# Output layers feature-major and a second 2x2 level in the layers with 4096 inputs

### What does this kernel compute?

```python
xn = layernorm(x)                               # x: (8192, 2048)
# branch 1
x1, z = split(xn @ W_in.T)                      # W_in (8192, 2048)
y  = (x1 @ conv_w.T) * D * silu(z)              # conv_w (4096, 4096)
a  = y @ W_out.T                                # W_out (2048, 4096)
# branch 2
h  = relu(xn @ W1.T + b1)                       # W1 (4096, 2048)
h  = relu(h @ W2.T + b2)                        # W2 (4096, 4096)
f  = h @ W3.T + b3                              # W3 (2048, 4096)
out = x + a + f
```

### What was edited?

The layers with 4096 inputs, the output layers now among them, go by pairs of groups, and products 5, 2 and 1 of most pairs get the second 2x2 level: seven inner products of 8 matmuls with 256 columns in place of two products of 16 matmuls with 512. The first pair of a layer stays plain, for products 5 and 2 also the second one. Of the four inner token sums of each of these products, one takes the place of a quarter of its form in SBUF; the other three are made once in each layer, stored to DRAM, and read back for every later pair through a ring of four buffers. Weight sums overwrite a raw block; the inner weight sums go to one set of four buffers. The weight blocks are loaded singly into twelve slots. The output layers are now feature-major, as the others are, with weights stationary and 512 token columns moving; x is handed in transposed as well, and the output is transposed on the host.

```diff
-def nth(q):
-    return q - Q0 + 1
+def nested(m, q):
+    if q <= Q1:
+        return q >= Q0
+    since = q - max(f for f in QFIRST if f <= q)
+    return m in DEEP and since >= (1 if m == 1 else 2)
...
             def inner(q, m, j, bank, lo, start=False):
-                w = w_inner(m, j)
-                for k in range(4):
+                w, x = w_inner(q, m, j), x_inner(q, m, j)
+                n = KTILES[layer(2 * q)] // 2
+                for k in range(n):
...
+            for q in range(G16 // 2, QL + 1):
+                g0, g1, N = 2 * q, 2 * q + 1, q + 1
...
+                if nested(1, q):
+                    inner_a(q, 1)
+                    product_4(g1)
+                    inner_b(q, 1)
+                    product_6(g0)
+                    inner_c(q, 1)
...
+                        product_7(g0)
+                        inner_d(q, 1)
...
+                elif nested(5, N):
+                    inner_a(N, 5)
+                    product_6(g1)
+                    inner_b(N, 5)
+                    product_7(g1)
+                    inner_a(N, 2)
+                    inner_c(N, 5)
+                    inner_b(N, 2)
+                    product_3(2 * N)
+                    inner_d(N, 5)
+                    inner_c(N, 2)
+                    product_3(2 * N + 1)
+                    inner_d(N, 2)
+                    product_4(2 * N)
...
+            def sum_6(g):
+                used(2, g // 2)
+                e.wait_ge(s_w[1], done(g))
+                e.tensor_tensor(blk(g, 2), blk(g, 2), blk(g, 0), ALU.subtract).then_inc(s_w[6], 1)
...
+                out, t2 = x_inner_sum(q, m, i), x_inner_sum(q, m, 2)
+                a, b = {2: (b22, b12), 3: (t2, b11), 4: (b21, t2)}[i]
+                e.tensor_tensor(out, a, b, ALU.subtract).then_inc(s_xt[m], 1)
...
+                    xn = nested(5, N)
+                    new = xn and made(UNO[(N, 5, 2)])
+                    if x1:
+                        for i in (2, 3, 4):
+                            inner_sum(q, 1, i)
+                    sum_6(g0)
+                    sum_7(g0)
+                    gate_21(g0)
+                    sum_5(n0)
+                    if new:
+                        token_sum(N, 5, 1)
+                    if x1:
+                        inner_12(q, 1)
+                    gate_21(g1)
+                    sum_5(n1)
+                    if new:
+                        token_sum(N, 5, 2)
+                        token_sum(N, 5, 3)
...
+                    if new:
+                        token_sum(N, 2, 1)
+                        token_sum(N, 2, 2)
+                    sum_6(g1)
...
+            def store_sum(n):
+                q, m, i = USES[n]
+                e.wait_ge(s_xt[m], x_count(m, q, i))
+                e.dma_start(ts_at(m, i), q_buf(n)).then_inc(s_ts[n % 4], 16)
+
+            def refill(k):
+                n = k + 4
...
+                e.dma_start(q_buf(n), ts_at(m, i)).then_inc(s_q[n % 4], 16)
...
+                if N <= QL:
+                    e.wait_ge(s_m[7], done(g0))
+                    load_block(2 * N + 1, 3)
...
             def out(g, b, src):
...
+                elif kind == "out":
+                    col = 97 + half * 8 + g - BASE[6]
+                    t = e.activation(dst, src, AF.Identity, bias=sCN[:, col:col + 1], scale=1.0)
...
-    out = np.concatenate([np.asarray(r["OUT"]) for r in res.results], axis=0)
+    out = np.concatenate([np.asarray(r["OUT"]).T for r in res.results], axis=0)
```

More of the change, by code:

```diff
@@ L21 @@
 NPAIR = 16
[L22 to L29, removed]
+WNAME = ["WX", "WZ", "W1", "WC", "W2", "WO", "W3"]
+KTILES = [8, 8, 8, 16, 16, 16, 16]
+PAIRS = [16, 16, 16, 16, 16, 8, 8]
+BASE = [0, 16, 32, 48, 64, 80, 88]
+KIND = ["copy", "silu", "relu", "gate", "relu", "out", "out"]
 DST = ["X1S", "ZS", "H1S", "GS", "H2S"]
 SRC = {3: "X1S", 4: "H1S", 5: "GS", 6: "H2S"}
-NG = len(WNAME) * NPAIR
+NG = sum(PAIRS)
 L = NG - 1
-G16 = 3 * NPAIR
+G16 = BASE[3]
+GO = BASE[5]
 BLK = {"11": 0, "22": 1, "12": 2, "21": 3}
@@ L119 @@
 SCRATCH = {5: 6, 1: 6, 2: 7}
-def nth(q):
-    return q - Q0 + 1
+def nested(m, q):
[3 more added lines that the diff above has]
+    return m in DEEP and since >= (1 if m == 1 else 2)
+NTH = {m: {} for m in INNER}
+PLAIN = {m: {} for m in INNER}
+for _m in INNER:
+    _n = _p = 0
+    for _q in range(1, QL + 1):
+        if nested(_m, _q):
+            _n += 1
+            NTH[_m][_q] = _n
+        else:
+            for _g in (2 * _q, 2 * _q + 1):
+                _p += 1
+                PLAIN[_m][_g] = _p
@@ new lines, in nth, with plain @@
+def nth(m, q):
+    return NTH[m][q]
+def plain(m, g):
+    return PLAIN[m][g]
+WSLOT = {}
+for _q in range(G16 // 2, QL + 1):
+    _a, _b = 2 * _q, 2 * _q + 1
+    if _q == G16 // 2:
+        _new = dict(zip([(_a, 0), (_a, 1), (_b, 0), (_b, 1), (_a, 2), (_a, 3), (_b, 2), (_b, 3)], range(8)))
+    else:
+        if _q == G16 // 2 + 1:
+            _new = dict(zip([(_a, 0), (_a, 1), (_b, 0), (_b, 1)], range(8, 12)))
+        else:
+            _new = {(_a, 0): WSLOT[(_b - 4, 2)], (_a, 1): WSLOT[(_a - 4, 0)],
+                    (_b, 0): WSLOT[(_b - 4, 0)], (_b, 1): WSLOT[(_b - 4, 1)]}
+        _new.update({(_a, 2): WSLOT[(_a - 2, 3)], (_a, 3): WSLOT[(_b - 2, 3)],
+                     (_b, 2): WSLOT[(_a - 2, 2)], (_b, 3): WSLOT[(_a - 2, 1)]})
+    WSLOT.update(_new)
@@ new lines @@
+WLOAD = {}
+_n = [G16 // 6] * 12
+for _q in range(G16 // 2, QL + 1):
+    for _i in (0, 1, 2, 3):
+        for _g in (2 * _q, 2 * _q + 1):
+            _n[WSLOT[(_g, _i)]] += 1
+            WLOAD[(_g, _i)] = _n[WSLOT[(_g, _i)]]
+USES = []
+for _q in range(G16 // 2, QL + 1):
+    if nested(1, _q):
+        USES += [(_q, 1, 2), (_q, 1, 3), (_q, 1, 4)]
+    if _q < QL and nested(5, _q + 1):
+        USES += [(_q + 1, 5, 2), (_q + 1, 5, 3), (_q + 1, 2, 2), (_q + 1, 5, 4), (_q + 1, 2, 3), (_q + 1, 2, 4)]
@@ new lines, with made, first_use, q_count @@
+UNO = {u: n for n, u in enumerate(USES)}
+def made(n):
+    q, m, i = USES[n]
+    return q - max(f for f in QFIRST if f <= q) == (1 if m == 1 else 2)
+def first_use(m, i, q):
+    return UNO[(max(f for f in QFIRST if f <= q) + (1 if m == 1 else 2), m, i)]
+def q_count(n, kind):
+    return sum(made(k) == kind for k in range(n % 4, n + 1, 4))
+def x_count(m, q, i):
+    if q <= Q1:
+        return i
+    return 4 + 4 * (layer(2 * q) - 3) + i
+def tile_no(g, b):
+    return (g % 2) * 4 + ("12", "21", "22", "11").index(b)
@@ L127, in st_val, with ring_val @@
+def ring_val(g):
+    return 16 * ((g - GO) // 2 + 1)
 def st_val(g):
@@ new lines, in by_k, with x_quarter, x_inner_sum @@
+        def by_k(ap, k):
+            return ap.rearrange("p (k t) -> p k t", k=k)
+        def x_quarter(q, m, kh, th):
+            n = KTILES[layer(2 * q)] // 2
+            return by_k(form(layer(2 * q), m), 2 * n)[:, n * kh:n * kh + n, th * 256:(th + 1) * 256]
+        def x_inner_sum(q, m, i):
+            if q <= Q1:
+                slot, lo = {5: (6, 0), 2: (6, 4096), 1: (3, 4096)}[m]
+                return by_k(f_at(slot, F16, lo + (i - 1) * 1024, 1024), 4)
+            if i == 1:
+                return x_quarter(q, m, 0, 1)
+            return by_k(q_buf(UNO[(q, m, i)]), 8)
@@ L311, in banks, with out_at, whole @@
             return (0, 1, 2) if g % 2 == 0 else (3, 4, 5)
[L313 to L317, removed]
         def act_rows(name, p):
             return dram[name][:, :].rearrange("p (b k t) -> p b k t", b=4, k=16)[:, :, p, :]
[L322 to L333, removed]
+        def out_at(g, b):
+            r0 = (int(b[0]) - 1) * 1024 + (g - BASE[layer(g)]) * 128
+            c0 = (int(b[1]) - 1) * 512
+            return dram["OUT"][r0:r0 + 128, c0:c0 + 512]
+        def whole(e, m, g):
+            if nested(m, g // 2):
+                e.wait_ge((s_ic, s_id)[g % 2][m], nth(m, g // 2))
+            else:
+                e.wait_ge(s_m[m], plain(m, g))
         def sync_program(e):
@@ L372, in sync_program, with load_block @@
                 load_w(g, 1)
[L373 to L385, removed]
+            def load_block(g, i):
+                c0 = ((g - BASE[layer(g)]) * 4 + i) * 2048
+                e.dma_start(blk(g, i), dram[WNAME[layer(g)]][:, c0:c0 + 2048]).then_inc(s_wr[WSLOT[(g, i)]], 16)
@@ L445, in sync_program @@
+            for u, b in enumerate(("22", "11")):
+                e.wait_ge(s_ring[tile_no(L, b)], ring_val(L - 2))
+                e.dma_start(tile(L, b), out_at(L, b)).then_inc(s_res[u], 16)
+            e.wait_ge(s_c22, done(L))
+            e.dma_start(out_at(L, "22"), tile(L, "22")).then_inc(s_end[0], 16)
+            e.wait_ge(s_c11, done(L))
+            e.dma_start(out_at(L, "11"), tile(L, "11")).then_inc(s_end[1], 16)
             for u in range(2):
@@ new lines, in add @@
+            def add(g, b):
+                t = tile_no(g, b)
+                if b in ("12", "21"):
+                    e.wait_ge(s_out[b], done(g) - NPAIR)
+                else:
```

(318 more changed lines are left out.)

862 lines of the change are left out of this document (343 added, 519 removed).

### What did one profiled run look like?

The page is one execution under the profiler, slowest core; times in us unless marked ns, Lnnn a source line. Parts: engine busy times, 40 slices in busy tenths (PEclk is TensorE's granted clock), DMA queues, the critical chain, the costliest instruction groups (busy, mean ns, idle before and its releaser), DMA issues.

```text
span 1770.9 us, 29419 instructions; the slowest of 8 cores (1766.6 to 1770.9 us)
## 1 busy us (share of the span) xinstructions
PE 1737.3 (98%) x10792; PEld 1053.0 (59%) x10792; DVE 1027.0 (58%) x1505; ACT 298.6 (17%) x571; POOL 151.1 (9%) x176
## 2 busy tenths in 40 slices
PE   5899999999999999999999999999999999999999
PEld 3456666666666544444444444444444888888888
DVE  6777777787777874444454743333334733356443
ACT  4222233333343200000000011111111100000000
POOL 0000000000000100000000000000000111112221
PEclk9999999999999999999999999999999999999999
DMA  9445544455455723443336633223336766997653
GB/s 283 131 159 167 160 152 156 165 167 167 137 178 177 259 75 140 143 143 136 106 116 215 237 119 119 88 91 119 119 119 217 223 134 135 210 265 138 116 106 56
DMA packets 64684, 272.00 MB, mean 154 GB/s; under 512 B 6560, under 2 KB 24480, under 8 KB 49056
## 3 DMA queue, kind: packets, MB, share of 16 engines
q1 hardware_dynamic: 31552, 169.88, 29.6%
q0 software_dynamic: 32448, 91.76, 19.4%
q10 hardware_dynamic: 544, 8.47, 1.9%
HBM read 211.37 MB, written 67.11 MB: 157 GB/s over the span
## 4 chain that ended last, share of the span: by engine, by line
PE 95%; DMA 2%; DVE 2%; issue 1%; SPq 0%; ACT 0%; DVEq 0%; ACTq 0%
PE ps L591 61%; PE ps L763 22%; PE ps L628 11%; DMA sW<-X 2%; PE ps L566 1%; DVE sF L817 0%; DVE sW L836 0%; SPq L338 0%; SPq L343 0%; DVE sST L784 0%; DVE sF L859 0%; DVE sF L856 0%; DVE sW L848 0%; DVE sW L845 0%; DVE sW L850 0%
## 5 line engine op out<-in xcount | busy, mean ns | idle before, releaser
L591 PE MATMUL ps<-sF,sW 128*128 128x512 bf16 (+1 forms) x5104 | 1131.9, 380 | 0.7 <-DVE sM L887 0.4
L591 PEld LDWEIGHTS ps<-sF,sW 128*128 128x128 f16 x5104 | 499.1, 98 | 566.8 <-issue 3.6
L836 DVE TENSOR_TENSOR sW<-sW 128x1024 f16<-128x1024 f16 (+1 forms) x390 | 341.5, 905 | 152.0 <-DMA sW<-W 113.9
L763 PE MATMUL ps<-sW,sF 128*128 128x256 f16 x3584 | 391.6, 273 | 0.0
L763 PEld LDWEIGHTS ps<-sW,sF 128*128 128x128 bf16 x3584 | 350.5, 98 | 41.2
L628 PE MATMUL ps<-sF,sW 128*128 128x256 f16 x1848 | 231.5, 273 | 5.8 <-DVE sW L850 5.8
L628 PEld LDWEIGHTS ps<-sF,sW 128*128 128x128 f16 x1848 | 180.8, 98 | 65.4 <-issue 7.5
L1316 ACT ACTIVATE sM<-ps 128x512 f32<-128x512 f32 x78 | 46.5, 596 | 490.8 <-PE ps L591 473.4
L887 DVE TENSOR_TENSOR sM<-ps,sM 128x512 f32<-128x512 f32 x78 | 53.8, 689 | 122.9 <-ACT sM L1316 122.9
L817 DVE TENSOR_TENSOR sF<-sF 128x2048 bf16<-128x2048 bf16 (+1 forms) x86 | 99.4, 1222 | 3.0 <-DMA sF<-H2S 2.0
L526 POOL DMA_DIRECT2D OUT<-sM x62 | 74.1, 1223 | 294.1 <-DVE sM L1164 122.8
(11 more groups left out here) (59 smaller groups left out, 559.8 us busy)
## 6 DMA issues: line engine op xcount, KB each, us to landing
sW<-W SPq DMA_DIRECT2D x48, 1024.0 KB, 9.7
sW<-WC SPq DMA_DIRECT2D x32, 1024.0 KB, 8.0
sW<-WX SPq DMA_DIRECT2D x32, 512.0 KB, 5.7
sW<-WZ SPq DMA_DIRECT2D x32, 512.0 KB, 4.9
sW<-W SPq DMA_DIRECT2D x32, 512.0 KB, 4.9
sW<-WO SPq DMA_DIRECT2D x16, 1024.0 KB, 8.2
OUT<-sM POOLq DMA_DIRECT2D x62, 256.0 KB, 5.5
ZS<-sM POOLq DMA_DIRECT2D x16, 512.0 KB, 5.1
```

Of the source, the lines that this page charges most:

```text
L591: mm = e.matmul(ps[bank][:], w[:, k * 128:(k + 1) * 128], x[:, k * TH:(k + 1) * TH], start=(m in (5, 2, 1) and k == 0), stop=(k == nk - 1) ...
L763: mm = e.matmul(ps[OB[m][u]][:, lo:lo + CW], f[:, k * TH + tp * 128:k * TH + (tp + 1) * 128], w[:, k * CW:(k + 1) * CW], start=(m in (5, 2 ...
L836: e.tensor_tensor(w_at(g, m), raw(g, a), raw(g, b), op).then_inc(s_w[m], 1)
```

### How long did it take before?

| | |
|---|---|
| time, median of 3 | 1770.6 us (1770.28 to 1770.76) |
| the profiled execution: its own time | 1772.44 us |
| its span on the slowest core | 1770.9 us (cores 1766.6 to 1770.9) |
| TensorE busy | 1737.3 us, 98% |
| VectorE busy | 1027.0 us, 58% |
| ScalarE busy | 298.6 us, 17% |
| DMA | 272.00 MB, mean 154 GB/s |
| chain that ended last | TensorE 95%, DMA 2%, VectorE 2%, issue 1% |

### What did the forecast say?

TensorE was taken to set the time from 690 us to the end. From 1770.6 us, less 41 for nesting and 4 for the output layers, plus 8 of new waits, came 1733 us; range 1723 to 1755.

### Did it help?

The kernel now needs 2.4% more time.

The changed kernel took 1810.35 us (median; 1804.69 to 1827.7): the ratio to the kernel before is 1.024, 95% interval [1.017, 1.0309]. It is slower, by 1.7 to 3.1%, where 1733 us had been forecast. The profiled execution took 1804.69 us; its slowest core, core 2, spans 1803.1 us.

The account below looks back on a forecast made before the run.

Parts of the forecast that it names:

- The matmul sum: Layers with 4096 inputs: 52 nested products, each 6.11 us in place of 6.91, save 41 us; output layers save 4 us.
- the output layers win 4 us: Output layers: 3,584 matmuls taking 391.6 us become 1,792 of 512 columns before nesting, 387 us, 4 us saved.
- A steady pair: Gate layer, nested pair: VectorE has about 34 us of work and TensorE needs 46 us, so it fits.
- the term for new waits: Pair first making token sums: sums ahead of product 6's weight sum make TensorE wait some 2 us in four layers, 8 us.
- The mean rate: DMA per pair: about 11 MB of weights, token sums and gate data, 240 GB/s, under 283 in the page's first slice.
- The rival named: Last weight block lands late under traffic: about 3 us wait per nested pair, longer at switches, about 1790 us; slower 0.06.

### Why was the prediction wrong?

The main cause: the matmul time was saved as forecast, about 45 us, but TensorE now waits 48 to 59 us on each core for weight sums and token sums whose transfers are issued late or stand behind others, and works at half clock after the longer waits, which costs 18 us more on the slowest core. With the transfers of token sums and of the last layer's input cut to an eighth, and two weight sums put ahead of token sums on VectorE, the same matmuls take 1728.9 us, 0.9758 of the kernel before; as the change was written, it is 1.024.

- **The matmul sum held.** Two products of 16 matmuls with 512 columns, 6.91 us together, become 56 with 256 columns in 6.11 us, 52 times, and the output layers win 4 us: that gave 1726 us without any waits, and the kernel freed of all but 2 us of its new waits took 1728.9. (52 x 0.80 is 41.6 and not 41, and 391.6 - 387 is 4.6; within 2 us this changes nothing.) A steady pair was reckoned at 46 us and measured 45.97 in the layer W2.

- **The step that failed was the term for new waits**: 8 us in all, charged to the pair that first makes token sums and put down to VectorE's additional sums ahead of product 6's weight sum. That wait was there and came to 6.1 us in four layers. But the new waits came to 59.4 us on the slowest core, and the half clock behind them cost 18 us: together 77.5 us in place of 8, and 1803.1 - 77.5 is 1725.6 us, the forecast without waits.

- **The largest part not seen was a buffer's store.** A token sum reuses a buffer whose former content must first have been stored to DRAM. In the layer WC that content lay ready at 681.3 us; its store was issued at 695.7, since the issuing engine takes its program in order and had a weight load ahead that waits for product 6; it landed at 703.4, and the weight sum for product 2 stood behind on VectorE. TensorE waited 25.3 us for that in four layers, and each time 2.0 to 2.7 us went to half clock after it. Weight sums first on VectorE took these waits away and brought the ratio from 1.024 to 1.0102.

- **Moving one wait uncovered the next.** With that order the issuing engine waited 21.7 us for the landing of stores in the following pair, the next weight blocks were issued behind that wait in a burst, the block that was needed landed 15.4 us after its issue, and TensorE stood still for 5.7 us there. The Trainium skill's page "DMA: Bandwidth & Descriptors" states, in "Anatomy of one DMA — SWDGE (gpsimd) path", that DMA engines do not wait on semaphores, and that a wait happens on the issuing sequencer before dispatch; this trace agrees: 21.7 us of waits on that sequencer, with two weight loads issued right after it.

- **The mean rate was the wrong test for the traffic.** The prediction held 240 GB/s per pair against 283 in a slice and took it that DMA would do. In the layer W2 it did: no core waited for a read of token sums there. But in the layer WC, which also reads gate data, reads of token sums took a median of 9.8 and 11.9 us to land at the two places where core 2 waited longest for them; before the last layer, 8 MB of its input shared the engines with weight blocks (38 us to landing for one that was issued there). Reads cut to an eighth were worth 1.7% of the time (1.0069 against 1.024), the last layer's loads cut to an eighth 1.3% (1.0106). The Trainium skill's page "DMA: Bandwidth & Descriptors" states, in "Queues, rings and completion order", that on each DMA engine descriptors are consumed in ring order; here a store of 64 KB took 6.6 us just behind a weight block that took 6.7, where a store of 512 KB had taken 7.7, which agrees.

- **The output layers won their 4 us and lost more to one wait.** Without any second level in these layers the rest of the change took 1.0053. Its slowest core spans 1780.2 us, with one new wait of 12.4 us at the switch to the last layer, for a weight sum whose blocks were long in landing; without that wait it would be some 3 us shorter than before.

- **The rival named was right in part.** It said that landings slow down under the traffic, that every nested pair waits 3 us and the layer switches longer, 1790 us in all. The time was on that side, and the switch to the last layer did wait longer (9.7 us for a weight sum, 6.4 for a token read). But most pairs did not wait at all; the waits stood at a few places: the pairs that make sums, the layer with gate data, the switches. Traffic alone is not the cause: with small reads the waits of 24 us behind the stores remained.

- **The clock was left out.** In the rows, the granted clock is 1.00 while TensorE works and falls to 0.50 (1.2 GHz) towards the end of the long waits; sixteen 256-column matmuls then take 3.36 us in place of 1.75. On the slowest core TensorE worked 36.2 us at 0.50 in nine stretches, 2.6 to 5.3 us in each. The Trainium skill's page "TensorE: Matmul & The Clock Gate" (Part 1) says that throttled is the default state and activity releases it; the trace agrees. The sum closes: 1803.1 us of span less 59.4 of waits and 18.1 of half clock is 1725.6, and the kernel freed of its waits spans 1727.3 with 2.1 us of them left.

What stays open: how the 85 us between 1.024 and 0.9758 divide among the edits. Taken away singly, VectorE's order was worth 24 us, the reads 30, the last loads 24, the stores 13 beside small reads; these overlap, and the interval of the change itself is 25 us wide. An order of the issuing engine's program that keeps all transfers whole and waits less was not tried.

### What carries over to other kernels?

When matmul time is taken away by new intermediate data, follow each new buffer through its whole life: who must be done before it may be written again, and what stands behind that wait in the in-order program of each engine, the DMA-issuing one too. A result that is needed next should never stand behind a wait for a store. And test the DMA load by bursts (which transfers are still under way when the one that is needed is issued) and count each long TensorE wait with what the half clock after it costs, about 2 us here.

### What did the runs show of the hardware?

- Nested groups of 8 matmuls with 256 columns and a change of bank between them ran without any seen cost: 45.97 us per pair, where 109 and 216 ns per matmul give 46.
- Just behind a weight block, landing time hardly followed size: 64 KB in 6.6 us and 512 KB in 7.7 us from issue in the same place. Over all reads of token sums size did tell: a median of 5.6 us for 512 KB and 2.6 us for 64 KB.
- Half clock: on core 2, waits of 5.0 to 9.7 us were followed by a granted clock of 0.50. Shorter ones went either way: after a wait of 2.64 us (at 691.6 us) the clock stayed at 1.00, after one of 2.29 us (at 771.8 us) it was 0.50 from 774 to 776 us, so the fall can come when work has already begun again.
